# One VectorE maximum over two PSUM score banks instead of one per bank

## The edit

A unit's maximum is no longer taken by itself. One VectorE instruction reduces both banks of a row tile, 2 x 2 x 154 scores, into four maxima, when both units of the row tile are there. The count that says "read" goes up once per row tile, so TensorE waits once, ahead of the even unit, until both banks have been read.

```diff
@@ -345,8 +345,8 @@
                                 pe.wait_ge(kt_copied, 5 * (b + 1))
                             else:
                                 pe.wait_ge(keys_odd, 64 * (b + 1))
-                    if u >= 2:
-                        pe.wait_ge(b_read, UNITS * m + u - 1)
+                    if u >= 2 and u % 2 == 0:
+                        pe.wait_ge(b_read, J * m + u // 2)
                     j, g = u // 2, 2 * gr + u % 2
                     pe.matmul(ps_b[:, u % 2, 0:2 * M].rearrange("p (a m) -> p a m", a=2),
                               xq[0:ROW_MAX, par, g, P * j:P * j + P], kb[0:ROW_MAX, par, g, :, 0:M],
@@ -876,14 +876,14 @@

             def maxima(m, first, last):

-                for u in range(first, last + 1):
-                    dve.wait_ge(b_ready, UNITS * m + u + 1)
-                    dve.tensor_reduce(nmax[:, u // 2, 2 * (u % 2):2 * (u % 2) + 2],
-                                      ps_b[:, u % 2, 0:2 * M].rearrange("p (a m) -> p a m", a=2),
+                for j in range(first // 2, last // 2 + 1):
+                    dve.wait_ge(b_ready, UNITS * m + 2 * j + 2)
+                    dve.tensor_reduce(nmax[:, j, :].rearrange("p (g a) -> p g a", g=2),
+                                      ps_b[:, :, 0:2 * M].rearrange("p g (a m) -> p g a m", a=2),
                                       AX_X, ALU.max, negate=True).then_inc(b_read, 1)

             def split_maxima(m):
-                dve.wait_ge(b_read, UNITS * (m + 1))
+                dve.wait_ge(b_read, J * (m + 1))
                 by_head = nmax[:, :, :].rearrange("p j q -> p (j q)")
                 high, low = (cs[:, :, :, :].rearrange("p j g (a s) -> p (j g a) s", s=2)[:, :, s] for s in range(2))
                 dve.tensor_copy(high.bitcast(F32R), by_head).then_inc(c_steps, 1)
```

## What the kernel has to compute

```python
q, k = _layernorm(q, ln_g, ln_b) * SCALE, _layernorm(k, ln_g, ln_b)   # per head
attn = jnp.einsum('bhnd,bhmd->bhnm', q, k)
attn = jax.nn.softmax(attn, axis=-1)          # the row maximum is subtracted first
out = jnp.einsum('bhnm,bhmd->bhnd', attn, v)
...
x = x + out @ Wp.T + bp
x = x + ffn(_layernorm(x))                    # sigmoid gate, squared relu
```

## Baseline

| what | value |
|---|---|
| time, median of 3 runs | 560.27 us (558.06 to 560.94) |
| the profiled execution's own time | 558.59 us |
| its span in the profile | 556.9 us |
| granted TensorE clock, mean | 0.912 |
| TensorE matmul busy | 440.7 us (79%) |
| VectorE busy | 318.9 us (57%) |
| ScalarE busy | 274.0 us (49%) |
| GpSimd busy | 106.8 us (19%) |

### Its profile

How to read it: one execution, slowest core, us unless ns; L and a number is a source line. 1 busy time by engine, 2 the same in 40 slices (tenths; PEclk the granted TensorE clock), 3 DMA queues, 4 the chain that set the end, 5 groups by cost and what they waited for, 6 DMA issues and landing times.

```text
span 556.9 us, 7134 instructions
## 1 busy us (share of the span) xinstructions
PE 440.7 (79%) x1968; PEld 275.7 (50%) x1968; DVE 318.9 (57%) x914; ACT 274.0 (49%) x519; POOL 106.8 (19%) x137
## 2 busy tenths in 40 slices
PE   2526858799889499998889589996799499979837
PEld 1314433355465355655466456574466355645524
DVE  5893327538964456649964376459945295454141
ACT  3204333536664257637573376548364386366333
POOL 5332000101612200202512201214221201110210
PEclk9955778998899969999899899999999799979968
DMA  6013414110504205010504204201405131100101
GB/s 234 1 38 75 146 38 89 30 49 2 115 4 126 96 1 116 30 58 2 113 1 149 72 12 103 88 1 27 88 1 182 37 77 39 40 4 1 39 0 38
DMA packets 18610, 32.87 MB, mean 59 GB/s; under 512 B 2416, under 2 KB 8944, under 8 KB 18184
## 3 DMA queue, kind: packets, MB, share of 16 engines
q1 hardware_dynamic: 16736, 27.15, 18.8%
q0 software_dynamic: 1040, 3.67, 2.0%
q10 hardware_dynamic: 816, 1.84, 0.9%
HBM read 7.40 MB, written 4.19 MB: 21 GB/s over the span
## 4 chain that ended last, share of the span: by engine, by line
PE 55%; DVE 15%; DMA 11%; ACT 10%; issue 6%; SPq 2%; POOL 0%; DVEq 0%; ACTq 0%; POOLq 0%
PE ps_w L287 18%; DMA xq<-ct 8%; PE ps_b L351 7%; PE ps_w L422 5%; PE ps_o L387 5%; PE ps_o L384 5%; PE ps_a L372 4%; PE ps_w L317 3%; ACT e L623 3%; PE ps_w L280 3%; DVE nmax L881 3%; PE ps_a L376 2%; PE ps_b L358 2%; DMA aux_sb<-aux 2%; ACT ct L616 1%
## 5 line engine op out<-in xcount | busy, mean ns | idle before, releaser
L881 DVE TENSOR_REDUCE nmax<-ps_b 128x2 f32<-128x308 f32 x256 | 110.1, 472 | 104.8 <-PE ps_b L351 99.9
L623 ACT ACTIVATE e<-ps_a 128x512 f32<-128x512 f32 x160 | 84.8, 608 | 39.6 <-PE ps_a L372 32.8
L351 PE MATMUL ps_b<-kb,xq 98*128 98x308 f32 x256 | 88.1, 405 | 13.4 <-DVE nmax L881 10.0
L372 PE MATMUL ps_a<-xq,kb 102*128 102x512 f32 x128 | 50.3, 477 | 40.0 <-DMA xq<-ct 30.6
L351 PEld LDWEIGHTS ps_b<-kb,xq 98*128 98x128 f32 x256 | 49.5, 202 | 54.7 <-DVE nmax L881 35.1
L1068 POOL TENSOR_TENSOR nm<-mv,minus_one 128x4 f32<-128x4 f32 x17 | 3.3, 196 | 302.1 <-DVE mv L798 302.1
L372 PEld LDWEIGHTS ps_a<-xq,kb 102*128 102x128 f32 x128 | 24.2, 207 | 56.4 <-issue 22.0
L627 ACT ACTIVATE osb<-ps_o 128x512 f32<-128x512 f32 x32 | 19.1, 597 | 58.6 <-PE ps_o L387 58.6
L422 PE MATMUL ps_w<-xk,w 128*128 128x512 f32 x64 | 35.9, 693 | 5.7 <-DVE xk L915 3.0
L287 PE MATMUL ps_w<-w,x1t 128*128 128x256 f32 x128 | 36.7, 439 | 3.0 <-DVE vr L841 2.6
L384 PE MATMUL ps_o<-e,vr 128*128 128x512 f32 x64 | 37.8, 675 | 0.9 <-ACT e L623 0.9
(11 more groups left out here) (120 smaller groups left out, 725.3 us busy)
## 6 DMA issues: line engine op xcount, KB each, us to landing
xq<-qh SPq DMA_DIRECT2D x64, 128.0 KB, 2.4
x_in<-x SPq DMA_DIRECT2D x9, 512.0 KB, 3.6
xq<-ql SPq DMA_DIRECT2D x32, 128.0 KB, 2.4
kb<-kb SPq DMA_DIRECT2D x4, 1020.0 KB
out<-rt POOLq DMA_DIRECT2D x7, 512.0 KB, 3.4
kr<-kr SPq DMA_DIRECT2D x4, 408.0 KB
w<-weights ACTq DMA_DIRECT2D x1, 1024.0 KB, 9.7
xq<-ct SPq DMA_DIRECT2D x64, 8.0 KB
```

The source lines that it names most:

```text
L351: pe.matmul(ps_b[:, u % 2, 0:2 * M].rearrange("p (a m) -> p a m", a=2), xq[0:ROW_MAX, par, g, P * j:P * j + P], kb[0:ROW_MAX, par, g, :, 0:M],
L372: done = pe.matmul(ps_a[:, n % 3, :], kb[0:ROWS, par, h // 2, h % 2, 0:M0], xq[0:ROWS, par, h // 2, :], start=True, stop=True)
L623: nc.scalar.activation(e[:, n % 10, :], ps_a[:, n % 3, :], ACT.Exp).then_inc(e_ready, 1)
L881: dve.tensor_reduce(nmax[:, u // 2, 2 * (u % 2):2 * (u % 2) + 2], ps_b[:, u % 2, 0:2 * M].rearrange("p (a m) -> p a m", a=2), AX_X, ALU.ma ...
```

## Expected

The prediction took the handover of two score banks between TensorE and VectorE as limiting where the change acts. Of 7.5 to 18 us delay, 4 to 9 us stay, less 1.3 us saved: 565 us, range 559 to 572.

## Measured

Change in run time: +3.7%.

The changed kernel takes 580.65 us (median of 10 runs, 576.65 to 589.63), the kernel before 560.60 us in the same comparison. The ratio is 1.0371, with a 95% interval of 1.0324 to 1.0418: slower by about 20 us.

The account below looks back on a forecast made before the run.

Parts of the forecast that it names:

- The merged maximum: VectorE's maxima over the score banks: one instruction over 616 elements takes 0.79 us against 0.86, saving 0.07 us a row tile.
- these saved 9 us: VectorE's saving over 128 row tiles; the chain sees its 3%, 1.3 us.
- A pair of refills: TensorE's score matmuls into both banks: second refill 0.37 us late, or 0.15 us net where VectorE arrives late anyway.
- About 50 such pairs: TensorE's 95 holds by the maxima, as about 50 pairs: 7.5 to 18 us of delay; other pairs lose nothing.
- About half of the delay: TensorE's late refills: about half falls into slack behind exponentials and DMAs; 4 to 9 us stay, less 1.3 us.
- The strongest way to the other side: Held stretches have VectorE behind; its saved 9 us return nearly half, later refills hide: 556 us; over 0.5% faster, chance 0.15.

## Review

### Why the prediction was wrong

The forecast was 565 us, range 559 to 572; 580.65 us were measured. The direction was right, the size too small by a factor of four to five, for two reasons. With the second of them taken away the changed kernel still took 572.39 us, at the range's upper edge.

**The main cause is the lost overlap of the two score banks.** With one instruction over both banks, TensorE can't refill one while VectorE reads the other. With 30 instructions set ahead of VectorE's loop, which removed the second cause, the changed kernel took 572.39 us against 558.9, ratio 1.0272 (1.0212 to 1.0333): some 13 to 15 of the 20 us. In the trace of the changed kernel 8.2 us were already lost ahead of the first jump back of VectorE's loop, where the second cause sets in: VectorE's last instruction there, the gate's product, starts at 242.45 us, before the change at 234.26. In the kernel before, making TensorE alone wait for both banks, with the two maxima as they were, took 569.39 us, ratio 1.0214; with VectorE also starting on the first bank only when the second matmul has ended, 576.57 us, ratio 1.0287. The time that TensorE's score matmuls stand behind the maxima grew from 10.0 to 23.9 and 28.8 us in these two. The waiting itself is only part of the price: in the traces the other matmuls took 9 to 13 us longer, at a lower granted clock.

**The second cause is VectorE's program itself.** The change shortens it, its loop slid to another place in the program, and at the two jumps back VectorE stood 5.33 and 5.19 us while instructions were read again. Twenty or thirty extra instructions ahead of the loop took away the reads and the stall, and the ratio to the kernel before fell from 1.0371 to 1.0133 and 1.0272, by 13 and 5.5 us; the size of this cause is known no better than that. The converse also held: in the kernel before, 56 instructions ahead of the loop brought both, and 569.23 us, ratio 1.0188.

Point by point:

- *The merged maximum takes 0.79 us instead of 0.86 for two in a row.* Right: 795 ns; the maxima's busy time fell from 110.1 to 101.8 us.
- *Of these saved 9 us the chain sees 1.3.* Not settled. Between the kernel that only lost the overlap (576.57 us, ratio 1.0287) and the changed kernel with its loop moved (ratio 1.0272) the intervals overlap; the spans differ by 4.4 us.
- *A pair of refills is 0.37 us late where VectorE is idle, 0.15 where it is behind.* Too large. At the place that the forecast read, the two refills now go together from 1.53 us after the first score matmul on, where they went 1.06 and 1.44 us after it; the second weight load ends 1.83 us after it instead of 1.63, 0.20 us late. VectorE started 0.04 us behind the second matmul and not 0.11, and the second refill followed the first by 0.11 us and not 0.22. Elsewhere the way from units 4 and 5 to the work behind units 6 and 7 grew by 0.23 us.
- *About 50 such pairs delay TensorE by 7.5 to 18 us.* At the lower end. When TensorE alone waits later, when VectorE also starts late, and in the changed kernel with 30 instructions ahead of the loop, the score matmuls stood 13.9, 18.8 and 13.9 us longer behind the maxima. But their own busy time fell by 7.6, 7.9 and 7.0 us, as two refills now go together; that leaves 6.3, 10.9 and 6.9 us of delay.
- *About half of the delay falls into slack behind exponentials and DMAs; 4 to 9 us stay.* **This step failed.** The spans of these three kernels grew by 10.4, 18.8 and 14.4 us. The slack that was named was smaller than forecast: TensorE's idle time behind exponentials and the DMA of the maxima, 39.8 us before, was 36.4, 38.9 and 41.0 us; all idle times other than that behind the maxima shrank together by 6.2, 5.6 and 2.0 us. The larger error is a term that the sum put at nothing: all other matmuls of TensorE, 352.6 us before, took 9.5, 12.8 and 9.3 us longer. The granted clock accounts for this: its mean was 0.912 before and 0.896, 0.889 and 0.888 in these three, and of TensorE's busy time 67.4 us lay in stretches at the lower of its two levels (1.2 GHz, the other being 2.4) before, and 86.7, 93.8 and 87.0 us in these three. Half of the increase, the time lost by running at half the clock, is 9.7, 13.2 and 9.8 us. It isn't an accident of single executions: over the executions of these comparisons the median clock was 0.910 before, and 0.896, 0.893 and 0.894 in the three. Why the clock was granted less when the refills came late stays open.
- *What the forecast left out altogether* is the stall at the jump back. A sum over instructions' durations has no term for the place at which a loop stands.
- *The strongest way to the other side, 556 us, if VectorE is what is behind in the held stretches.* It didn't come about: VectorE's idle time for the score matmuls rose from 99.9 to 126.5 us, so it was waiting more, not less.

### What to carry to other kernels

Before merging two instructions that work on the two halves of a double buffer, ask what the halves were for: 0.07 us saved per pair was paid for with about 0.2 us of TensorE's time per handover, and in the traces the matmuls elsewhere then took 9 to 13 us longer at a lower granted clock. A sum of delays less slack misses that, so compare the clock too. After any edit of a kernel with a hardware loop, look at the instruction queue's packets and at idle time without a releaser at the jump back: a change of program length alone moved this kernel by 5 to 13 us, up in one kernel and down in the other, and would be read as an effect of the edit.

### What the hardware showed that was not expected

A shorter loop was fetched again where a longer one was not. By the built programs, VectorE's loop stood at places 194 to 531 of its block of code before (337 instructions) and at 174 to 447 after (273). Loops at 194 to 467, 204 to 477 and 194 to 499 weren't read again; one at 250 to 587 was. All six agree with one picture: blocks of 128 instructions, a loop over three of them staying in place, and one over four losing its first block before the jump. For this, 66 to 81 instructions of other code must stand ahead of place 0: a loop of 273 covers four blocks only where it starts in the last 16 places of one. The edges themselves weren't measured, so the picture is an inference from six programs.

The Trainium skill (Runtime: NRT & Kernel Launch, Instruction fetch mechanics) states that a taken branch whose target is no longer held makes the engine wait for a fetch; this case's trace agrees, with 5.33 us of idle time and five instruction packets in the pass behind the jump. The same section of the Trainium skill has two held blocks of 16 KiB, or 256 instructions, each. The packets of the instruction queue q14, which came and went with edits of VectorE's program alone, had 8,192 bytes, and two blocks of 256 don't fit the six programs: if the loop at 174 to 447 doesn't lie in two of them, the one at 250 to 587 does, and yet it was read again. Here the measurement decides. With 64 bytes for an instruction, as the Trainium skill states (Vector Engine (DVE) Microarchitecture Reference, Instruction fetch and dispatch), such a packet holds an estimated 128.

TensorE's clock fell together with the stall. In the changed kernel TensorE stood 3.79 us, and the eight matmuls of L317 behind it took 4.74 us at a mean granted clock of 0.76, a mix of its two levels of 2.4 and 1.2 GHz. In the kernel before with 56 instructions ahead of VectorE's loop it stood 1.95 us, and the same eight took 5.52 us at 0.65. Without the stall, in the kernel before and in the changed kernel with 30 instructions ahead of the loop, they took 3.62 and 3.60 us at 1.00.
